# A low-rank linear kernel: the indices' matmul moved amid the warming matmuls, and one high part moved ahead of a bank read

### What does this kernel compute?

```python
def ref(x, idx, W, b, lora_As, lora_Bs):        # R = 16, SCALING = 2
    base_out = jnp.einsum('bti,oi->bto', x, W) + b
    A, Bm = lora_As[idx], lora_Bs[idx]          # (8, 1024, 16), (8, 16, 1024)
    lora_h = jnp.einsum('bti,bir->btr', x, A)
    lora_out = jnp.einsum('btr,bro->bto', lora_h, Bm)
    return x + base_out + lora_out * SCALING
```

### Which lines change?

The indices' load is issued on ScalarE ahead of W's first half instead of behind it. The 20 warming matmuls become 13 ahead of the indices' matmul and 4 behind it. On ScalarE, in the first round, the high part of T1's first pair is made ahead of the read of h's first bank.

```diff
-WARM, WARM_N = 20, 256
+WARM, WARM_MORE, WARM_N = 13, 4, 256
...
+            act.dma_start(idx_sb[:], idx).then_inc(idx_loaded, 16)
             act.dma_start(a12(0)[:, FIRST], w[0, HALF, :, FIRST]).then_inc(w_first_loaded, 16)
-            act.dma_start(idx_sb[:], idx).then_inc(idx_loaded, 16)
             act.wait_ge(x_loaded[B21][0], 16)
...
             high_w(S1T1, PAIRS[0])
-            fh(0, 0)
             act.wait_ge(t1_done, 1)
             high_x(0, S1T1, PAIRS[0])
+            fh(0, 0)
             act.wait_ge(s1_done, 2)
             high_w(S1T1, PAIRS[1])
...
-            for _ in range(WARM):
-                nc.tensor.matmul(g[3][:, 0:WARM_N], ones[:, 0:P], ones, start=True, stop=True)
-
+
+            def warm_up(count):
+                for _ in range(count):
+                    nc.tensor.matmul(g[3][:, 0:WARM_N], ones[:, 0:P], ones, start=True, stop=True)
+
+            warm_up(WARM)
 
             pe.wait_ge(idx_made, 1)
             nc.tensor.matmul(IDX_ALL, nc.const_aps.tensor(1.0, (1, P), F32), idx_f[:], start=True, stop=True
                              ).then_inc(idx_spread, 1)
+            warm_up(WARM_MORE)
```

### What did one profiled run look like?

One profiled execution on the slowest core, in us unless ns is written; L12 is line 12 of the kernel. 1 busy time (PEld: TensorE's weight loads), 2 busy tenths in 40 slices (PEclk: granted clock), 3 DMA queues, 4 the chain that ended last, 5 costly groups with the idle time before them and its releaser, 6 DMA issues.

```text
span 177.7 us, 2284 instructions
## 1 busy us (share of the span) xinstructions
PE 173.7 (98%) x854; PEld 139.0 (78%) x854; DVE 113.3 (64%) x140; ACT 73.1 (41%) x95; POOL 27.2 (15%) x30
## 2 busy tenths in 40 slices
PE   8999999999999999999999999999999999999992
PEld 5787787687888888888888768888888888888881
DVE  4999887999999999902481258299930393620023
ACT  3247628424459976271422040842311646226000
POOL 1367331188400030000012200000000000000000
PEclk9999999999999999999999999999999999999998
DMA  5999996062201632888079100023000000604106
GB/s 174 319 398 389 385 384 199 2 236 63 59 0 30 207 118 86 240 327 295 0 256 282 56 0 4 0 95 141 0 0 0 6 0 0 238 0 182 58 0 236
DMA packets 12925, 24.27 MB, mean 137 GB/s; under 512 B 1650, under 2 KB 2162, under 8 KB 12914
## 3 DMA queue, kind: packets, MB, share of 16 engines
q1 hardware_dynamic: 11664, 20.72, 33.2%
q0 software_dynamic: 960, 3.15, 5.4%
q10 hardware_dynamic: 290, 0.26, 0.6%
HBM read 15.73 MB, written 8.39 MB: 136 GB/s over the span
## 4 chain that ended last, share of the span: by engine, by line
PE 88%; DVE 6%; issue 3%; ACT 1%; DVEq 0%
PE g L797 16%; PE g L801 16%; PE g L793 16%; PE h L793 10%; PE h L801 10%; PE h L797 10%; PE g L865 3%; PE h L806 3%; PE g L872 2%; DVE w_lo L546 2%; DVE fa L652 1%; PE g L806 1%; DVE x_lo L557 1%; DVE x_sb L601 1%; DVE x_sb L592 1%
## 5 line engine op out<-in xcount | busy, mean ns | idle before, releaser
L377 ACT ACTIVATE x_hi<-x_sb 128x1024 fp32r<-128x1024 f32 (+1 forms) x31 | 29.8, 961 | 43.3 <-PE h L793 12.6
L557 DVE TENSOR_TENSOR x_lo<-x_sb,x_hi 128x1024 fp32r<-128x1024 f32 (+1 forms) x20 | 21.3, 1066 | 18.2 <-ACT x_hi L377 16.7
L793 PE MATMUL g<-x_hi,w_hi 128*128 128x512 f32 x96 | 31.0, 392 | 0.0
L801 PE MATMUL g<-x_hi,w_lo 128*128 128x512 f32 x96 | 30.8, 390 | 0.0
L557 DVE TENSOR_TENSOR x_over<-x_sb,x_hi 128x1024 fp32r<-128x1024 f32 x12 | 14.7, 1222 | 14.7 <-ACT x_hi L377 14.7
L793 PEld LDWEIGHTS g<-x_hi,w_hi 128*128 128x128 f32 x96 | 17.9, 188 | 4.6 <-issue 0.8
L797 PE MATMUL g<-x_lo,w_hi 128*128 128x512 f32 x64 | 21.0, 392 | 0.1
L801 PEld LDWEIGHTS g<-x_hi,w_lo 128*128 128x128 f32 x96 | 18.0, 188 | 3.8
L793 PE MATMUL h<-x_hi,w_hi 128*128 128x512 f32 x64 | 20.4, 394 | 0.0
L797 PE MATMUL h<-x_lo,w_hi 128*128 128x512 f32 x64 | 20.0, 389 | 0.0
L801 PE MATMUL h<-x_hi,w_lo 128*128 128x512 f32 x64 | 20.0, 389 | 0.0
(11 more groups left out here) (75 smaller groups left out, 237.6 us busy)
## 6 DMA issues: line engine op xcount, KB each, us to landing
x_sb<-x SPq DMA_DIRECT2D x32, 256.0 KB, 5.3
out<-fa SPq DMA_DIRECT2D x24, 256.0 KB, 2.1
w_raw<-w SPq DMA_DIRECT2D x15, 256.0 KB, 7.9
out<-fb SPq DMA_DIRECT2D x7, 256.0 KB, 2.0
w_raw<-w ACTq DMA_DIRECT2D x1, 128.0 KB, 3.4
w_raw<-w SPq DMA_DIRECT2D x1, 128.0 KB, 3.3
a_raw<-lora_a,a_at POOLq DMA_INDIRECT x8, 5.0
out<-fb SPq DMA_DIRECT2D x1, 128.0 KB, 1.9
```

What stands on the lines that cost most here:

```text
L377: nc.scalar.activation(x_high(s, p, k), x_source(p, k), ACT.Copy).then_inc(x_hi_done[p], 1)
L557: nc.vector.tensor_tensor(x_low(s, p, k), x_source(p, k), x_high(s, p, k).bitcast(F32), ALU.subtract).then_inc(x_lo_done[p], 1)
L793: return nc.tensor.matmul(bank[j][:], w_high(p, k)[:, j * P:(j + 1) * P], x_high(s, p, k), start=start, stop=False, skip_group_check=p in ...
L801: return nc.tensor.matmul(bank[j][:], w_low(p, k)[:, j * P:(j + 1) * P], x_high(s, p, k), start=False, stop=(k == HALF - 1), skip_group_ch ...
```

### What were the times without the change?

| what | value |
|---|---|
| time, median of 3 runs | 179.46 us (179.21 to 180.0) |
| profiled execution: its own time, its span | 179.62 us, 177.7 us |
| TensorE matmul busy | 173.7 us (98%) |
| VectorE, ScalarE, GpSimd busy | 113.3 us (64%), 73.1 us (41%), 27.2 us (15%) |
| VectorE busy from 50 to 60 us | 9.94 of 10 us |
| the two DMA issues on ScalarE, W's first half, then the indices | at 0.74 and 1.18 us |
| weight loads of the warming matmuls, longest and shortest | 152 ns, 103 ns |
| VectorE's sum T1, first pair (L592) | 24.84 us, for 1.22 us |
| chain of waits, shares of the span | TensorE 88%, VectorE 6%, issue 3% |

### What was expected?

TensorE, busy for 98% of the span, was taken as the bound. Gains of 0.35 us at the start and 0.48 us at S2T2 sum to 0.83 us, giving 178.7 us, range 178.0 to 179.7.

### Did it help?

About level: a run takes 0.46% more time than it did.

| | before | after |
|---|---|---|
| median | 179.38 us | 180.66 us |
| lowest and highest execution | 178.91 and 180.09 us | 178.63 and 182.39 us |
| profiled execution: its time, its span | 179.62 us, 177.7 us | 178.63 us, 176.8 us |

The change made the kernel slower: the ratio is 1.0046, with a 95% interval of 1.0031 to 1.0062. The median lies 0.7% up, the ratio less, because the executions after the change fall into two groups with nothing between 179.57 and 180.42 us: 5 of 22 lie at 178.63 to 179.57 us, 15 at 180.42 to 181.14 us, and two longer ones are left out of the ratio as disturbed. The profiled execution is the fastest of the 22, so its trace shows what the change can gain and not why the median is longer.

What follows compares the result with a forecast made beforehand.

Steps and rivals of the forecast that it cites:

- The middle: T1's high part, made before the bank read, removes TensorE's 0.52 us wait at the S2T2 product, gaining some 0.48 us.
- The start: Before TensorE's first product: earlier indices and fewer warming matmuls let it begin at 5.3 instead of 5.65 us.
- The sum of 0.83 us: Whole kernel: 0.35 us from the start plus 0.48 us at the S2T2 product.
- the lead of 0.35 us: First product begins 0.35 us earlier; kept because later operands of this stage are ready over a microsecond before use.
- The way to slower: Gap before indices' matmul delays TensorE's clock; first products at twice their 0.22 us spacing, about 180.2 us; slower 0.14.

Runs made afterwards that it cites:

- second set of runs: The changed kernel run once more with no edit: median 180.61 us, ratio 1.0048 (1.0014 to 1.0082).
- second trace with the same start: Kernel before with only ScalarE's order changed, T1's first high part ahead of h's first bank read: median 179.05 us, ratio 0.9985.

### Why was the prediction wrong?

The main cause: the change takes three of the 20 warming matmuls away and leaves TensorE idle ahead of the first product (0.59 us in the profiled execution), and in most executions TensorE's clock then rises only well after that product has begun. This costs about 1.6 us, more than the change gains (0.9 us of the span in the profiled execution, but only 0.24 us on average over the five short executions: 179.14 us against a median before of 179.38).

Three runs show it. With the warming matmuls split into 13 and 4 and nothing else changed, five of ten executions took 180.64 to 181.45 us, the rest 178.86 to 179.16. With 7 more warming matmuls behind the indices' matmul, and all else of the change kept, the ten executions lay at 178.97 to 179.86 us, while six of ten of the changed kernel lay at 180.58 to 181.45 us. With only 9 warming matmuls and none behind, all four executions took 180.41 to 181.14 us, and the trace of one shows the first eight matmuls at 1.2 GHz, until about 9.0 us. In both traces of short executions of the changed kernel the clock was up by 4.3 us, ahead of the pause.

No trace of a long execution of the changed kernel itself was caught. That its long group is this same thing is concluded from the group's coming and going with the warming matmuls, and from its size: its 15 long executions average 180.71 us and its 5 short ones 179.14, 1.57 us apart, and 1.57 us were lost at the low clock in the trace with nine (that both figures are the same to the last digit is chance). Whether the three matmuls fewer or the pause weighs more was not separated. A late load also made one execution long (180.46 us, with all 20 warming matmuls ahead and the loads in their new order, where a block of x held TensorE's weight loads up for 1.14 us), but only two of ten executions were long there.

Point by point:

- That TensorE bounds the kernel, so that the change can gain only at its start and at the S2T2 product, was right for the gains. In the profiled execution TensorE was 0.48 us ahead at the low-rank matmuls and 0.96 us ahead at S2T2, and the span was 0.9 us shorter.
- The middle was right in mechanism. T1's first high part ahead of the bank read was forecast to take away a wait worth 0.48 us. With this part alone the wait of 0.52 us left the trace, and the median fell by 0.45 us (179.05 against 179.50 us); the ratio puts the gain at 0.27 us, with an interval from 0.54 us to none. It does not come in every execution: when the changed kernel was run once more, a block of W landed late in the profiled execution and 0.33 us of the wait were back.
- The start was right for the profiled execution: the first product was forecast at 5.3 us and began at 5.29. One step on the way there was off. The indices' load landed so soon that their cast was done at 2.15 us and not near 4.1. So TensorE did not pause ahead of the indices' matmul, as forecast, but behind the four later warming matmuls, where it waited for W's first half, now second.
- That the profiled execution took 178.63 us, beside a forecast of 178.7, is in part luck: it is the fastest of 22. The sum of 0.83 us was more than the short executions gained on average, 0.24 us here and 0.37 us in the second set of runs (179.13 against 179.50 us).
- The step that failed is that the lead of 0.35 us is "kept", with the first products at their old spacing: the sum put the cost of a later clock at nothing, and it measured about 1.6 us in most executions. The sum took for granted that the clock would be up by 5.3 us. The prediction saw weight loads of 152 and 103 ns among the warming matmuls and took the short ones for the last, a sign that the clock rises before they end. In the trace they are the first (0.7 to 0.9 us); the loads up to 4.6 us all take 152 ns, and the first product's go 278, 222, 188 ns from 5.7 us on. The spacing that the prediction itself quotes says the same: warming matmuls of 256 columns 0.22 us apart run at 256 / 0.22 us, about 1.2 GHz, half the rate of the products, whose 512 columns take as long. So the 20 warming matmuls were spent at the low clock, which rose near 5.9 us in that trace, just as the product began, and near 5.0 us in a second trace with the same start. There was little to spare, and the change spent some of it.
- The way to slower was named rightly, with its price: first products at half speed for 2 to 3 us, about 180.2 us. The trace with nine warming matmuls has 3.4 us of it (5.6 to 9.0 us), and the changed kernel's median is 180.66 us. The pause lay elsewhere than forecast, as said; with the split into 13 and 4 alone it lay where the prediction had it, ahead of the indices' matmul, and half the executions were long there too. What was wrong is the chance, 0.14, and the range, which ends at 179.7 us: it was the usual case, 17 of 22 executions.

The Trainium skill, "TensorE: Matmul & The Clock Gate", section "What's actually happening", says that "the default state is throttled, and activity releases the throttle" and that the moment differs from run to run. The traces agree: with the same 20 warming matmuls and the same loads the rise came near 5.9 us in one trace and near 5.0 us in another, and with only nine warming matmuls near 9.0 us.

### What carries over to other kernels?

Before warming work is cut or split, find in the trace when the clock really rises, by the spacing or the weight loads in order of time, since the shortest and longest of a group do not say which came first; if it rises only as the real work begins, the warming is not idle time to be harvested. A single good trace of a change that touches the clock proves little: look at the spread of the times, and if they fall into two groups, ask which group the trace is from. Here the part worth keeping was the one that had nothing to do with the start, ScalarE's new order, 0.45 us by itself in the median, 0.27 us by the ratio.

### What did the runs show that was not expected?

The profile's figure for the granted clock does not show this loss. Busy time by stretch in the execution with nine warming matmuls (us of the stretch; its length, then busy us and instructions of TensorE's matmuls, its weight loads, VectorE, ScalarE and GpSimd; granted clock; DMA share; GB/s), and the same stretch in the changed kernel's short execution:

```profile
7.00:9.00 2.00, 2.00 (x6) 1.58 (x5) 1.94 (x6) 0.63 (x1) 1.17 (x1) 1.00 0.96 323
```

```profile
7.00:9.00 2.00, 2.00 (x10) 1.67 (x9) 1.97 (x5) 0.63 (x1) 1.30 (x2) 1.00 0.94 279
```

Both read 1.00, with 6 matmuls in one and 10 in the other. In these traces the record of the granted clock begins only with its rise (at 9.0 and 3.9 us), and the figure counts the time before it as full. So at the start of an execution the spacing and the weight loads show the level, and this figure does not. Only a few long executions, 181.39 us for one, carried a mean of 0.99.

The place of a small load in the order of issue mattered more than reckoned: the indices' load was used 1.23 us after its issue (0.74 to 1.97 us) when it went out first, and 3.05 us after (1.18 to 4.23 us) behind W's first half.
